# A recurrent layer on one core: two per-channel products taken off VectorE, and the last two turns of its pipeline merged into one interleaved tail

## The chip, the cores and the metric

The program runs on one core of one Trainium2 chip. TensorE (PE) multiplies matrices into PSUM banks, VectorE (DVE), ScalarE (ACT) and GpSimd (POOL) work elementwise on SBUF tiles and PSUM banks, SyncE (SP) issues most of the transfers. Each engine runs its own list of instructions strictly in order and waits on semaphores for the others. The metric is the device time in microseconds (us) of one execution; lower is better.

## The reference, cut to what matters

Two layers follow each other: a cross-attention with a feed-forward network, and a recurrent layer in the manner of RWKV. Only the second is changed. For each of 16 batches with 128 positions and 256 channels (32 heads of 8):

```
xa  = ln(x);  sx = shift(xa) - xa
xxx = tanh((xa + sx * maa_x) @ maa_w1)            # 5 x 32 columns: the mixing network
xm_j = xa + sx * (maa_stack_j + xxx_j @ maa_w2_j) # j = k, w, v, r, g
w = exp(-exp(time_decay + tanh(xw @ td_w1) @ td_w2));  r, k, v, g = projections
per step:  a = k (x) v;  out = r . (u * a + s);  s = a + w * s
og = groupnorm(out);  x1 = x + (og * g) @ Wo
xc = ln(x1);  sx2 = shift(xc) - xc
xk2, xr2 = xc + sx2 * ffn_maa_k, xc + sx2 * ffn_maa_r
result = x1 + sigmoid(xr2 @ Wfr) * (relu(xk2 @ Wfk)**2 @ Wfv)
```

The part `r . (u * a)` of a step is `v` times the sum over a head of `u * r * k`; the kernel computes it apart from the state, as a bonus.

## The kernel before

The attention takes the first 265 us, the feed-forward network runs to about 341 us, and the recurrent layer fills the rest. The layer works on groups of two batches (`GB = 2`), so 8 groups (`NG = 8`); a tile of a group is 128 channels by 2 halves (`EB`) by 256 positions (`N`).

`iterations` runs turns c = -1 to 9. In a turn every engine calls its `run(x, e, f, m, t)`, with five groups in different stages: `x` (c+2) is loaded, `e` (c+1) is normalised and gets its mixing input, `f` (c, the front) is mixed and projected, `m` (c-1, the middle) is scanned, `t` (c-2) goes through the output stages. The text below calls turn c "turn c". At the edges groups are missing: turn 1 has no `t`, turn 7 no `e`, turn 8 only `m` = 7 and `t` = 6, turn 9 only `t` = 7. The order within a turn is written out by hand, once for each engine; the semaphore waits are the only coupling.

What the text speaks of, in the order in which it comes in a turn on its engine:

- **DVE** (`vector`): `scan(0)` (four scans, L1259, then one product by r, "rs", L1262), four `z` products (`mix`, L1248), the bonus product (L1272), `reciprocal` (L1276), two more `z`, the normalising product `on` (L1284), the gate product `gs` (L1289), `scan(1)`, statistics and residual sum `x1`, `scan(2)`, for `e` the shift `sx` (L1226) and **`mixin` = sx * maa_x + xa** (L1236, two instructions), for `t` the shift `sx2`, `xk` and `xr` (L1316), `scan(3)`, the final sum `og` (L1321), the last two `z`, for `f` **`ruk` = r * u * k** (L1327, two instructions), and for `t` the output product `y` (L1333).
- **PE** (`tensor`): for `t` the centring (L1000), the mixes of `f` (L964), the variance (L1011), for `m` the bonus sum over `headsum` (L1019) and the gate projection, the spreading of the inverse deviation (L1035), projections of `f` between the four head sums `sums(i)` of `m` (L984), the output projection `Wo`, transposes, `project` by `Wr` (L971), then `mixing(e)` (L949, L951: `maa1` on `mixin`), `Wfk` (L1070), `sums(3)`, `Wfr` and `Wfv` (both L991). A float32 matrix product is shown as two records, each with its weight load.
- **POOL** (`gpsimd`): `mixed` (z + xa, L885), `gated` (L912), `key_value(i)` (L900 a small copy, L901 the product that a scan works on; units 2 and 3 for `m`, 0 and 1 for `f`), the powers for the deviations, and last `out` = y + x1 (L926).
- **ACT** (`scalar`): evacuations and nonlinear functions; `mixing_tanh(e)` waits for `mixing(e)`, and the decay `ewd` of the next scan comes behind it.
- **SP** (`sync`): the rows of v are broadcast by 16 transfers a turn (`g_vbc`), on which `key_value` waits.

All tiles of the output stages (`cent`, `sq`, ..., `y`) and their banks T6 and T7 exist once, so two groups can't be in these stages at a time.

## Time and profile before

| | |
|---|---|
| median of 3 runs | 701.28 us (697.77 to 709.01) |
| the profiled execution | 700.24 us |
| its span, first to last instruction | 697.3 us |
| mean granted clock of TensorE | 0.926 of full |
| busy: PE / DVE / ACT / POOL | 79% / 76% / 49% / 44% |
| stretch 411.46 to 599.85 us (second unit of turn 2 to that of turn 7) | 5 turns of 37.7 us |
| final `og` sum of group 7 ends | 657.29 us |

The profiled execution took 2.94 us more than its span; that lies before the first and behind the last instruction. In the timelines a line gives start, length, engine, source line, operation, output and inputs; "x8" merges eight instructions of a kind, and the bracket says how long the engine was idle before it and what released it. The granted clock is given as a share of full: 1.00 is TensorE's upper level of 2.4 GHz, 0.50 its lower level of 1.2 GHz.

### The profile page before, as it was taken

How to read it: one execution, taken by the hardware profiler on the slowest of the kernel's cores; microseconds unless marked ns; L12 is line 12 of the kernel's file. 1: busy time of each engine (PE TensorE's matmuls, PEld its weight loads, DVE VectorE, ACT ScalarE, POOL GpSimd, SP SyncE). 2: the span in 40 equal slices, each digit the busy share in tenths (PEclk: the TensorE clock that was granted, in tenths of full speed). 3: DMA queues.
4: the chain of work that ended last, by engine and by line, in shares of the span. 5: the costliest groups of instructions: out<-in, count | busy, mean ns of one | idle time of the engine just before them, and what ended most of it. 6: DMA issues, size and time to landing. Idle time of an engine off the chain costs nothing. (4 is left out here: it accounts for less than half of the span.)

```text
span 697.3 us, 11409 instructions
## 1 busy us (share of the span) xinstructions
PE 551.0 (79%) x3728; PEld 291.0 (42%) x3728; DVE 529.8 (76%) x1050; ACT 339.6 (49%) x648; POOL 305.3 (44%) x355
## 2 busy tenths in 40 slices
PE   2489998999888989878687697978898888975634
PEld 1223333333333323333254364645665555653423
DVE  6677998899887884476237899998989999888621
ACT  4114887888876878532232244434444352423222
POOL 4344456545653102233027464755565564553110
PEclk9999999999998999999779999999999999988766
DMA  7755657785658736471217636244352616171000
GB/s 221 222 132 127 155 149 185 202 183 156 185 159 200 198 99 184 126 199 55 62 24 128 95 58 104 64 75 94 49 120 41 112 14 108 33 120 31 0 15 15
DMA packets 97114, 78.44 MB, mean 112 GB/s; under 512 B 11521, under 2 KB 91937, under 8 KB 97057
## 3 DMA queue, kind: packets, MB, share of 16 engines
q1 hardware_dynamic: 92576, 71.44, 44.8%
q10 hardware_dynamic: 4480, 6.29, 3.3%
q8 instruction: 30, 0.49, 0.3%
q14 instruction: 28, 0.22, 0.1%
HBM read 31.30 MB, written 29.36 MB: 87 GB/s over the span
## 5 line engine op out<-in xcount | busy, mean ns | idle before, releaser
L282 DVE TENSOR_REDUCE mx<-bank 128x2 f32<-128x512 f32 x256 | 168.3, 684 | 36.3 <-PE bank L154 31.5
L227 ACT ACTIVATE prob<-bank 128x512 f32<-128x512 f32 x256 | 147.4, 603 | 47.4 <-PE bank L161 44.1
L154 PE MATMUL bank<-KS,QS 48*128 48x256 bf16 x512 | 102.2, 296 | 30.0 <-DVE mx L282 10.7
L161 PE MATMUL bank<-QS,KS 50*128 50x256 bf16 x512 | 99.1, 283 | 0.8 <-ACT prob L227 0.6
L176 PE MATMUL bank<-prob,VA 128*32 128x256 f32 x1024 | 85.6, 407 | 0.4 <-ACT prob L227 0.4
L885 POOL TENSOR_TENSOR g_xm<-g_z,g_xa 128x256 f32<-128x256 f32 x80 | 53.8, 698 | 68.7 <-DVE g_z L1248 68.7
L1259 DVE TENSOR_TENSOR_SCAN g_S<-bank,g_a 128x256 f32<-128x256 f32 x128 | 77.5, 665 | 4.0 <-POOL g_a L901 4.0
L154 PEld LDWEIGHTS bank<-KS,QS 48*128 48x128 bf16 x512 | 30.1, 96 | 113.3 <-DVE mx L282 69.9
L901 POOL TENSOR_TENSOR g_a<-g_vbc,g_k 128x1016 f32<-128x1016 f32 x32 | 75.9, 2372 | 0.0
L343 POOL TENSOR_TENSOR parts<-rest,zero 128x512 bf16<-128x512 f32 x16 | 16.7, 1042 | 104.7 <-DVE rest L308 104.7
L1262 DVE TENSOR_TENSOR g_S<-g_S,g_r 128x1024 f32<-128x1024 f32 x32 | 59.5, 1859 | 1.1
L351 POOL TENSOR_SCALAR xn<-xpe,mv,rstd 128x128 f32<-128x128 f32 x52 | 40.7, 794 | 1.4
L1248 DVE SCALAR_TENSOR_TENSOR g_z<-bank,g_vec,g_sx 128x256 f32<-128x256 f32 x80 | 34.1, 475 | 7.3 <-PE bank L964 6.9
L984 PE MATMUL bank<-g_S,g_headsum 128*32 128x256 f32 x256 | 21.8, 415 | 17.5 <-DVE g_S L1262 17.5
L161 PEld LDWEIGHTS bank<-QS,KS 50*128 50x128 bf16 x512 | 29.4, 95 | 10.3 <-ACT prob L227 7.2
L176 PEld LDWEIGHTS bank<-prob,VA 128*32 128x32 f32 x1024 | 20.4, 109 | 29.1 <-issue 22.1
L1070 PE MATMUL bank<-g_xk,g_Wfk 128*128 128x256 f32 x64 | 19.5, 457 | 12.3 <-DVE g_xr L1316 12.3
L548 POOL TENSOR_TENSOR f_cn<-f_ctx,f_rden 128x512 f32<-128x512 f32 x8 | 10.1, 1266 | 40.7 <-DMA f_q<-q_scratch 40.7
L934 PE MATMUL bank<-ident,g_xn 128*128 128x128 f32 x64 | 12.1, 320 | 18.9 <-ACT g_xn L1086 18.9
L246 ACT ACTIVATE qkvT<-bank,ln_consts 128x256 f32<-128x256 f32 x32 | 16.2, 561 | 21.9 <-PE bank L195 21.9
L900 POOL COPY g_a<-g_s 128x8 f32<-128x8 f32 x32 | 8.2, 257 | 41.4 <-DMA g_vbc<-g_v 41.4
L195 PE MATMUL bank<-ident,xn 128*128 128x128 f32 x64 | 13.1, 340 | 16.2 <-DVE xn L301 14.4
(146 smaller groups left out, 1076.3 us busy)
## 6 DMA issues: line engine op xcount, KB each, us to landing
g_vbc<-g_v SPq DMA_DIRECT2D x128, 128.0 KB, 3.9
raw_scratch<-raw SPq DMA_DIRECT2D x16, 512.0 KB, 3.3
stack_scratch<-parts SPq DMA_DIRECT2D x32, 192.0 KB, 2.9
QS<-stack_scratch SPq DMA_DIRECT2D x32, 192.0 KB, 3.7
KS<-stack_scratch SPq DMA_DIRECT2D x32, 192.0 KB, 4.5
xin<-in_x_ctx ACTq DMA_DIRECT2D x16, 256.0 KB, 3.1
stack_scratch<-parts SPq DMA_DIRECT2D x32, 128.0 KB, 2.8
q_scratch<-qkvT SPq DMA_DIRECT2D x16, 128.0 KB, 3.3
```

The source lines that it names most:

```text
L154: m = nc.tensor.matmul(SM[s % 2][:, a * T:(a + 1) * T], QS[b.slot][rows, 2 * tp + a, qb * 128:(qb + 1) * 128], KS[b.slot][rows, 2 * tp + a ...
L161: m = nc.tensor.matmul(SC[u % 2][:, a * T:(a + 1) * T], KS[cur.slot][rows, 2 * tp + a, kb * 128:(kb + 1) * 128], QS[cur.slot][rows, 2 * tp ...
L176: last = nc.tensor.matmul(VB[tp // 2][32 * j:32 * j + 32, (tp % 2) * T:(tp % 2 + 1) * T], VA[prev.slot][:, kb, 2 * tp + a + NTILE * hh, :] ...
L227: nc.scalar.activation(prob[u % NPROB][:, :, :].rearrange("p a t -> p (a t)"), SC[u % 2][:, :], ACT.Exp, scale=1.0 / math.sqrt(D0)).then_i ...
L282: nc.vector.tensor_reduce(mx[:, qb, NTILE * hh + 2 * tp:NTILE * hh + 2 * tp + 2], SM[hh][:, :].rearrange("p (a t) -> p a t", a=2), AX_X, A ...
L351: last = nc.gpsimd.tensor_scalar(xn[:, j, :], xpe[x.slot][:, j, :], mv[:, j, 0:1], rstd[:, j:j + 1], ALU.subtract, ALU.mult)
L885: nc.gpsimd.tensor_tensor(bl(xm[mix][f.slot][:, eb, :]), bl(mix_buffer(f, i)), xa[f.slot][:, eb, :, 1:L1 + 1], ALU.add).then_inc(s["xm"], 1)
L901: nc.gpsimd.tensor_tensor(a4[:, :, :, 1:L1], v4[:, :, :, 0:L1 - 1], key, ALU.mult).then_inc(s["kv"], 1)
L984: last = nc.tensor.matmul(pair(STATE)[H1 * j:H1 * j + H1, jq, :], headsum[:, hb, 0:H1], SS[i % 2][:, j, :], start=(hb == 0), stop=(hb == E ...
L1248: nc.vector.scalar_tensor_tensor(mix_buffer(f, i), mix_bank(f, i), v(f"stack{kind}", eb), sx[f.slot][:, eb, :], ALU.add, ALU.mult).then_in ...
L1259: last = nc.vector.tensor_tensor_scan(SS[i % 2][:, j, :], pair(DECAY)[:, hb, :], aS[i % 2][:, j, :], 0.0, ALU.mult, ALU.add)
L1262: nc.vector.tensor_tensor(SS[i % 2][:, :, :], SS[i % 2][:, :, :], rT[m.slot][:, hb:hb + 1, :].broadcast_to((128, JH, N)), ALU.mult).then_i ...
```

## The change

1. **Mixing network on scaled weights.** At the start DVE computes `maa1x` = maa_x * maa_w1 (and `headsum_u` = u * headsum), four small products behind the attention. `mixing(e)` no longer reads `mixin`: it adds `maa1` on xa and `maa1x` on sx in the bank. The tile `mixin` and its two DVE instructions a turn are gone; PE has 8 products (16 records) in place of 4 (8 records).
2. **The bonus with u in its weights.** `ruk` is now r * k, one POOL instruction over 128x512, between `mixed(8, 10)` and `key_value(1, f)`; the bonus sum uses `headsum_u`. The two DVE instructions (L1327) are gone.
3. **Merged last turns.** Turns 8 and 9 of all engines but SP are replaced by a written order in which the stages of group 6 (`AHEAD`) and group 7 (`LAST`) alternate. Group 7 gets tiles and banks of its own: tiles that are free by then (`xm`, `z`, `ew`, `xn`, `xa`, `sx`, `kT`, `vT`, `rT`, `x_in`) and the two mixing banks, and the first set of norm tiles. The four scans of group 7 stand close together now, and its `key_value(2)` and `(3)` come ahead of `gated` of group 6.

The stages that were written inside `run` are functions of their own now; in turns up to 7 their order is as before, but for points 1 and 2. The core of the diff:

```diff
-            pe.wait_ge(s["mixin"], e.n + 1)
+            pe.wait_ge(s["xa"], e.n + 1)
             for eb in range(EB):
-                nc.tensor.matmul(feat(e)[:, 0:N], maa1[:, eb, 0:128], mixin[:, eb, :], start=(eb == 0), stop=(eb == EB - 1))
+                nc.tensor.matmul(bl(feat(e)[:, 0:N]), maa1[:, eb, 0:128], xa[e.slot][:, eb, :, 1:L1 + 1], start=(eb == 0), stop=False)
+            pe.wait_ge(s["sx"], e.n + 1)
             for eb in range(EB):
-                last = nc.tensor.matmul(feat(e)[0:DM, N:2 * N], maa1[:, eb, 128:160], mixin[:, eb, :], start=(eb == 0), stop=(eb == EB - 1))
+                nc.tensor.matmul(feat(e)[:, 0:N], maa1x[:, eb, 0:128], sx[e.slot][:, eb, :], start=False, stop=(eb == EB - 1))
+            for eb in range(EB):
+                nc.tensor.matmul(bl(feat(e)[0:DM, N:2 * N]), maa1[:, eb, 128:160], xa[e.slot][:, eb, :, 1:L1 + 1], start=(eb == 0), stop=False)
+            for eb in range(EB):
+                last = nc.tensor.matmul(feat(e)[0:DM, N:2 * N], maa1x[:, eb, 128:160], sx[e.slot][:, eb, :], start=False, stop=(eb == EB - 1))
             last.then_inc(s["maa"], 1)
...
             mixed(8, 10)
+            if f:
+                need(pool, s["cb"], f.n)
+                pool.wait_ge(s["evac"], f.n * PJ + J_R + 1)
+                nc.gpsimd.tensor_tensor(cols(ruk), cols(rT[f.slot]), cols(kT[f.slot]), ALU.mult).then_inc(s["ruk"], 1)
...
+    usual = Output(cent, sq, on, gated, sd, rg, x1, xn2, xa2, sx2, xk, xr, kk, th2, y, T6, T7, 1)
+    final = Output(xm[0][0], xm[1][0], xm[2][0], xm[3][0], z[0][0:GB * H1, 0:L1], z[1][0:GB * H1, 0:L1], ew, xn, xa[0], sx[0],
+                   kT[0], vT[0], rT[0], x_in[0], x_in[1], MIX[0], MIX[1], 0)
...
+        def everything():                # tensor
+            iterations(pe, run)
+            bonus(LAST); centred(AHEAD); gates(LAST); variance(AHEAD)
+            sums(LAST, 0); sums(LAST, 1); spread(AHEAD); sums(LAST, 2); sums(LAST, 3)
+            centred(LAST); projected(AHEAD); variance(LAST); output_features(AHEAD)
+            spread(LAST); projected(LAST); keys(AHEAD); receptance(AHEAD)
+            output_features(LAST); values(AHEAD); keys(LAST); receptance(LAST); values(LAST)
...
+        def everything():                # vector
+            iterations(dve, run)
+            scan(LAST, 0); bonus(LAST); scan(LAST, 1); inverse(AHEAD); scan(LAST, 2)
+            normalised(AHEAD); gates(LAST); scan(LAST, 3); summed(LAST); residual(AHEAD)
+            inverse(LAST); output_offset(AHEAD); normalised(LAST); shifted(AHEAD)
+            residual(LAST); output_offset(LAST); shifted(LAST); output(AHEAD); output(LAST)
...
+        def everything():                # gpsimd
+            iterations(pool, run)
+            key_value(2, LAST); key_value(3, LAST); gate(AHEAD); deviation(AHEAD)
+            gate(LAST); deviation(LAST); output(AHEAD); output(LAST)
...
+        def everything():                # scalar
+            iterations(act, run)
+            squares(AHEAD); gate_tanh(LAST); deviations(AHEAD); scaled(AHEAD); squares(LAST)
+            deviations(LAST); output_norm(AHEAD); scaled(LAST); output_affine(AHEAD); output_norm(LAST)
+            squared_keys(AHEAD); output_affine(LAST); receptance_tanh(AHEAD)
+            squared_keys(LAST); receptance_tanh(LAST)
```

In the last four blocks several calls are drawn together on a line; in the file each has its own. `sums(LAST, i)` and `projected` are L984 and the L991 product by `Wo`; `keys`, `receptance`, `values` are the products by `Wfk`, `Wfr`, `Wfv`.

## Rows read from the trace of the kernel before

**Rows 1.** Busy time by stretch: stretch, length, then PE, PEld, DVE, ACT, POOL, PE clock.
```profile
411.46:599.85 188.39, 157.36 (x820) 106.41 (x820) 174.05 (x291) 79.20 (x156) 106.59 (x120) 0.95 0.43 75
...
657.29:697.30 40.01, 19.41 (x70) 14.43 (x68) 7.29 (x17) 9.76 (x17) 4.68 (x5) 0.69 0.04 13
```

**Rows 2.** Timeline of turn 6 on DVE and POOL: start, length, engine, line.
```profile
578.66 2.95 DVE L1316 SCALAR_TENSOR_TENSOR g_xr<-g_sx2t,g_vec,g_xa 128x256 f32<-128x256 f32 x2
...
578.79 2.54 POOL L901 TENSOR_TENSOR g_a<-g_vbc,g_k 128x1016 f32<-128x1016 f32 x1
...
589.66 0.69 DVE L1333 SCALAR_TENSOR_TENSOR g_y<-g_th,bank 128x512 f32<-128x512 f32 x1 [0.73 <-issue]
...
591.24 1.26 POOL L926 TENSOR_TENSOR g_out<-g_y,g_x 128x512 f32<-128x512 f32 x1
...
592.73 1.23 DVE L1262 TENSOR_TENSOR g_S<-g_S,g_r 128x1024 f32<-128x1024 f32 x1
...
598.52 0.81 DVE L1284 TENSOR_TENSOR g_on<-g_cent,bank 128x256 f32<-128x256 f32 x2 [0.60 <-PE bank L1035]
```

**Rows 3.** Timeline of turn 6 on PE.
```profile
573.77 3.68 PE L971 MATMUL bank<-g_xm,g_Wr 128*128 128x256 f32 x8 [0.34 <-ACT g_xa L1103]
...
578.20 1.13 PE L949 MATMUL bank<-g_mixin,g_maa 128*128 128x256 f32 x4 [0.18 <-ACT g_r L1172]
...
579.26 1.05 PE L951 MATMUL bank<-g_mixin,g_maa 128*32 128x256 f32 x4
...
581.67 1.99 PE L1070 MATMUL bank<-g_xk,g_Wfk 128*128 128x256 f32 x8 [1.36 <-DVE g_xr L1316]
...
585.27 0.64 PE L984 MATMUL bank<-g_S,g_headsum 128*32 128x256 f32 x8 [1.61 <-DVE g_S L1262]
```

**Rows 4.** Timeline of turn 4: mixing, `xr`, first `key_value`, last head sums.
```profile
503.75 1.13 PE L949 MATMUL bank<-g_mixin,g_maa 128*128 128x256 f32 x4 [0.18 <-ACT g_r L1172]
...
504.76 0.88 DVE L1316 SCALAR_TENSOR_TENSOR g_xr<-g_sx2t,g_vec,g_xa 128x256 f32<-128x256 f32 x2
...
505.25 2.58 POOL L901 TENSOR_TENSOR g_a<-g_vbc,g_k 128x1016 f32<-128x1016 f32 x1
...
509.29 0.64 PE L984 MATMUL bank<-g_S,g_headsum 128*32 128x256 f32 x8 [1.51 <-DVE g_S L1262]
```

**Rows 5.** Groups by form over the span: count, busy, mean ns, idle before.
```profile
L1327 DVE SCALAR_TENSOR_TENSOR g_ruk<-g_r,g_vec,g_k 128x256 f32<-128x256 f32 x16 | 11.8, 775 | 0.2 <-ACT g_r L1172 0.2
...
L912 POOL TENSOR_TENSOR g_gated<-g_on,g_gs 128x512 f32<-128x512 f32 x8 | 10.1, 1264 | 23.5 <-ACT g_on L1137 23.5
...
L1236 DVE SCALAR_TENSOR_TENSOR g_mixin<-g_sx,g_vec,g_xa 128x256 f32<-128x256 f32 x16 | 7.0, 482 | 0.3
```

**Rows 6.** Timeline of turn 3 on PE: `Wr` projection, last head sums.
```profile
461.87 1.99 PE L971 MATMUL bank<-g_xm,g_Wr 128*128 128x256 f32 x8 [0.34 <-ACT g_xa L1103]
...
473.38 0.64 PE L984 MATMUL bank<-g_S,g_headsum 128*32 128x256 f32 x8 [1.61 <-DVE g_S L1262]
```

**Rows 7.** Timeline of turn 1 on DVE and POOL: its first and last unit.
```profile
372.00 2.33 POOL L901 TENSOR_TENSOR g_a<-g_vbc,g_k 128x1016 f32<-128x1016 f32 x1
...
373.19 2.22 DVE L1262 TENSOR_TENSOR g_S<-g_S,g_r 128x1024 f32<-128x1024 f32 x1
...
394.86 3.12 DVE L1262 TENSOR_TENSOR g_S<-g_S,g_r 128x1024 f32<-128x1024 f32 x1
```

**Rows 8.** Timeline of DVE behind the attention, where the setup products will stand.
```profile
264.89 0.69 DVE L654 TENSOR_TENSOR f_res<-bank,f_q 128x512 f32<-128x512 f32 x1 [2.10 <-PE bank L570]
```

**Rows 9.** Timeline of the last two turns, 8 and 9.
```profile
629.48 1.23 DVE L1262 TENSOR_TENSOR g_S<-g_S,g_r 128x1024 f32<-128x1024 f32 x1
...
635.35 2.43 DVE L1259 TENSOR_TENSOR_SCAN g_S<-bank,g_a 128x256 f32<-128x256 f32 x4
...
656.60 0.69 DVE L1321 TENSOR_TENSOR g_og<-bank,g_og 128x512 f32<-128x512 f32 x1 [0.86 <-PE bank L984]
...
683.81 3.78 PE L1070 MATMUL bank<-g_xk,g_Wfk 128*128 128x256 f32 x8 [3.71 <-DVE g_xr L1316]
```

More of the change, by code:

```diff
@@ L435 @@
 EARLY = 2
+@dataclass
+class Output:
+    cent: object
+    sq: object
+    on: object
+    gated: object
+    sd: object
+    rg: object
+    x1: object
+    xn2: object
+    xa2: object
+    sx2: object
+    xk: object
+    xr: object
+    kk: object
+    th2: object
+    y: object
+    bank6: object
+    bank7: object
+    norm: int
 class Pair:
@@ new lines, in gates, with spread, projected @@
+        def gates(m):
+            pe.wait_ge(s["evac"], m.n * PJ + J_V + 1)
+            project(m, MIX_G, w["Wg"], PROJ_B, "projg")
+        def spread(t):
+            o = stage(t)
+            pe.wait_ge(s["vg"], t.n + 1)
+            for b in range(GB):
+                r = slice(H1 * b, H1 * b + H1)
+                last = nc.tensor.matmul(spread_banks(o)[b], hsel[r, :], o.rg[r, :], start=True, stop=True)
+            last.then_inc(s["rb"], 1)
+        def projected(t):
+            o = stage(t)
+            pe.wait_ge(s["gated"], t.n + 1)
+            to_positions(o.gated, w["Wo"], o.bank7, "wo")
@@ new lines, in output_features, with keys @@
+        def output_features(t):
+            o = stage(t)
+            to_features(o.xn2, o.bank6, "normed2", t.n, "feat2")
+        def keys(t):
+            o = stage(t)
+            pe.wait_ge(s["xk"], t.n + 1)
+            for ob in range(EB):
+                for eb in range(EB):
+                    last = nc.tensor.matmul(pair(o.bank7)[:, ob, :], w["Wfk"][:, eb, ob * 128:(ob + 1) * 128], o.xk[:, eb, :],
+                                            start=(eb == 0), stop=(eb == EB - 1))
+            last.then_inc(s["kkp"], 1)
@@ L954, in run, with receptance, values @@
+        def receptance(t):
+            o = stage(t)
+            to_positions(o.xr, w["Wfr"], o.bank6, "rrp")
+        def values(t):
+            o = stage(t)
+            pe.wait_ge(s["kk"], t.n + 1)
+            to_positions(o.kk, w["Wfv"], o.bank7, "fvp")
         def run(x, e, f, m, t):
@@ L1031, in run @@
             if t:
-                pe.wait_ge(s["vg"], t.n + 1)
-                for b in range(GB):
-                    r = slice(H1 * b, H1 * b + H1)
-                    last = nc.tensor.matmul(RB[b], hsel[r, :], rg[r, :], start=True, stop=True)
-                last.then_inc(s["rb"], 1)
-            sums(0)
+                spread(t)
+            if m:
+                sums(m, 0)
             if f:
@@ L1045, in run @@
             if t:
[L1046 to L1048 removed]
+                projected(t)
+            if m:
+                sums(m, 1)
             if f:
@@ L1066, in run @@
             if t:
-                pe.wait_ge(s["xk"], t.n + 1)
-                for ob in range(EB):
-                    for eb in range(EB):
-                        last = nc.tensor.matmul(pair(T7)[:, ob, :], w["Wfk"][:, eb, ob * 128:(ob + 1) * 128], xk[:, eb, :],
-                                                start=(eb == 0), stop=(eb == EB - 1))
-                last.then_inc(s["kkp"], 1)
-            sums(3)
-            if t:
-                to_positions(xr, w["Wfr"], T6, "rrp")
-                pe.wait_ge(s["kk"], t.n + 1)
-                to_positions(kk, w["Wfv"], T7, "fvp")
-        return {NPAIR: [lambda: features(first)], NPAIR + 1: [lambda: mixing(first)]}, lambda: iterations(pe, run)
+                keys(t)
+            if m:
+                sums(m, 3)
+            if t:
+                receptance(t)
+                values(t)
+        def everything():
+            iterations(pe, run)
+            bonus(LAST)
+            centred(AHEAD)
+            gates(LAST)
+            variance(AHEAD)
+            sums(LAST, 0)
+            sums(LAST, 1)
+            spread(AHEAD)
+            sums(LAST, 2)
+            sums(LAST, 3)
+            centred(LAST)
+            projected(AHEAD)
+            variance(LAST)
+            output_features(AHEAD)
+            spread(LAST)
+            projected(LAST)
+            keys(AHEAD)
+            receptance(AHEAD)
+            output_features(LAST)
+            values(AHEAD)
+            keys(LAST)
+            receptance(LAST)
+            values(LAST)
+        return {NPAIR: [lambda: features(first)], NPAIR + 1: [lambda: mixing(first)]}, everything
     def scalar(act):
@@ L1134, in run @@
             if t:
[L1135 to L1138 removed]
+                scaled(t)
             if f:
```

475 lines of the change are left out of this document (290 added, 185 removed).

## The prediction

> **What bounds the kernel now.** I read the busy times by stretch first, then the timelines of single turns engine by engine, because the chain of waits reaches back only 15 us. In the five full turns DVE is busy 174.05 of 188.39 us (92%), PE 84%, POOL 57% [rows 1]. In the last 40.01 us nothing is crowded: DVE 7.29, PE 19.41, at 0.69 of the full clock. There one group walks alone through a chain of dependent steps. So two limits: DVE's order in turns 2 to 6, latency in turns 8 and 9.
>
> DVE is not simply full. In turn 6 the two `xr` products take 2.95 us, where turn 4 shows 0.88; POOL's `key_value(0)` starts at 578.79, before the second of them [rows 2]. PE then waits: `Wfk` stands 1.36 us idle for `xr`, the last head sums another 1.61 for the product by r, and `Wfr`, `Wfv` and DVE's `y` follow PE rigidly; `y` (589.66) stood idle for PE although `ruk` was already done [rows 2, 3]. In turn 4 `xr` ended before `key_value(0)` began (505.25), and its last head sums came 5.54 us after its mixing, against 7.07 us in turn 6 [rows 3, 4].
>
> **Point 1, mixin.** Removed: 2 x 0.48 us of DVE work in seven full or partial turns and once at the opening [rows 5]. What it is worth is read where PE waits. Without it `xr` of turn 6 would start at 577.86 and end at 578.7, before 578.79, so 0.8 + 2.07 = 2.9 us earlier than now. But PE gets 8 more records. Four cost 1.06 us to the next group, eight 1.99 [rows 3]; I take 1.65 (bounds 1.6 and 2.1). Mixing now ends at 580.31, then 581.95; `Wfk` follows at once, 1.9 us to the head sums: 583.8 in place of 585.27. DVE's product by r is done by 582.4. Gain **1.5 us**, set by PE, not the 2.9 of DVE. Three turns (2, 5, 6) have this pattern: 4.5 us. Turn 4 had no collision: 503.75 + 3.7 + 1.9 = 509.3 against 509.29 [rows 4], gain **0**. In turn 3 the `Wr` projection ran at the upper clock (1.99 us for eight against 3.68), so mixing, freed from its wait on `mixin`, can start at 464.5 and PE is ready at 470.2; DVE is ready at 473.3 - 2.9 = 470.5, against 473.38: gain **2.8** [rows 3, 6]. Turns 2 to 6: 7.3 us.
>
> Turn 1 has no `t`. Without `mixin` the last product by r starts 0.8 us earlier, ahead of the `key_value(0)` that stretched it from 1.23 to 3.12 [rows 2, 7]: gain 0.8 + 1.9 = **2.7**; PE's longer mixing ends at the same time as this product. I take 2.6.
>
> Losses: the opening mixing runs on an idle PE at the lower clock; eight more records, half of them hidden, cost 1.8 us by the 3.68 for eight [rows 3], less the 0.9 of `mixin`: **-0.7** (0 to -2). The mixing of turn 0 ends 1.6 us later, and ACT's decay for the first scan stands behind its tanh: the scan starts some 0.3 us later. The four products of the setup, each no larger than the 128x256 of [rows 5] and so below 0.5 us, fall in 2.10 us in which DVE waits for the feed-forward's first product [rows 8]: 0; without that cover up to 2 us.
>
> **Point 2, ruk.** Removed: 0.78 us x 2 a turn on DVE; added: one POOL instruction, nearest row `gated` of the same form, 1.26 us [rows 5]. DVE gains **0**: behind `ruk` it waits for PE's `Wfv` anyway, and with less before it it just waits longer. POOL is not the bound, but queued behind `ruk` are `key_value(1)` and `out`. `out` ends at 592.50 and DVE's product by r starts at 592.73 [rows 2]; POOL's chain from the last `z` grows by 1.26 less 0.5 of contention with the old `ruk`, so this product will find POOL at work and wait 0.5 us. Behind it DVE has 0.60 us of idle time before `on` [rows 2], which PE sets; that cover takes the 0.5: **0** (bounds 0 and -0.6 a turn). In turn 1 there is no cover: `key_value(1)` started at 372.00 and will start at 373.2, and DVE's first product by r, which wants to start at 373.4 and was stretched to 2.22 by it [rows 7], waits for it to end at 375.4: **-1.2** (+0.5 if DVE comes first, -2.3 as the worst). `cb` needs `ruk` 3 us later than it comes: 0.
>
> The Trainium skill (GPSIMD Engine Reference, Engine selection) says elementwise arithmetic belongs on VectorE, since GpSimd takes about twice as long for two inputs. By it `ruk` would cost 1.9 us on POOL, and each turn would lose another 0.1 to 0.6 us; the row of `gated` gives 1.3 times, which decides here.
>
> Body: 7.3 + 2.6 - 0.7 - 1.2 = 8.0; the tight spots (0.1 us at each `on`) leave **7.7 us**.
>
> **Point 3, merged tail.** Turn 7 is left alone (0). *To the final `og`:* from the end of the first product by r of group 7 (630.71) DVE has three units of 2.43 + 1.23 = 3.7 us, and four short instructions of 0.7 to 0.8 each (`y` and `on` are such) [rows 2, 9]; 11.0 + 3.0. `key_value(2)` is ready to start at 629.6, runs behind the product by r, ends at 633.0; `key_value(3)` starts behind the second scan and ends at 637.4, before its scan at 641. So POOL holds nothing up, and the 4.7 us from 630.71 to the second scan at 635.35 shrink to 0.7. With head sums at the lower clock (1.1) the final `og` starts at 645.9 in place of 656.60: **+10.7** (8 to 11).
> *From there:* now 26.5 us from the end of this sum to `Wfk` at 683.81 and 13.5 more to the end [rows 9]. Interleaving puts group 6 in the way. Following each queue by the durations of turn 9: `spread(LAST)` waits on PE behind `output_features(AHEAD)` about 2.3 us, ACT's `scaled` and `output_norm` cost no more, `values(AHEAD)` ends before `xk` of group 7 is there. I get `Wfk` of group 7 at 675.1 with every PE group at the lower clock until then: **-2.2** (0 to -9: three groups of eight at 3.1 us standing wholly in the path). *The end:* `Wfk` took 3.78 us [rows 9] where the upper clock gives 1.99 [rows 3], and `Wfr` follows it; PE is busier just before than it was, so part of this comes back: **+1.0** (0 to 3). Tail: **9.5 us**.
>
> **Sum.** 700.24 - 7.7 - 9.5 = 683.0 for the profiled execution; the median shown stands 1.0 above it, so **684.0 us**.
>
> **Rivals.**
> A. *PE takes DVE's place.* In turn 6 its clock is at the lower level in `Wr` [rows 3]. For it: PE becomes the bound between mixing and `y`, so a fall there counts in full (1.8 us for eight records), where DVE's wait hid it before. The body gives 1.5; 701.3 - 1.5 - 9.5 = 690.3. Chance 0.22.
> B. *Heads of queues in the tail.* One late step (PE's `output_features`, ACT's `scaled`) holds both groups in turn; with the -9 above as the bound and -6 as its middle, 689 us. Against it: the engines stand idle for half of the last 40 us. 0.12.
> C. *The port.* POOL's `ruk`, `key_value(1)` and `out` stand back to back, and DVE's two-input products wait for a whole POOL instruction. If the product by r falls behind each time by 1.3 us beyond its cover, turns 1 to 6 lose 7: 691. That this is how the collision goes is seen at 578.66 [rows 2]. 0.08. The Trainium skill (SBUF — State Buffer, Who interferes with whom) states the same: whichever of the two starts first has the shared port for the whole instruction. Here products with one input in a bank run through it unharmed.
> D. *Slower.* The low clock spreads over mixing and `Wfk` in each of turns 2 to 6: 24 records at 0.46 in place of 0.23 us [rows 3] cost 5.5 us a turn, 27.5 in five, against the 17.2 gained: 711.6 us. It decides from the point where about 15 of these records a turn run at 1.2 GHz. Against it: mixing itself ran at the upper level in turns 4 and 6 [rows 3, 4]. 0.04.
> That point 1 does nothing since the bank is freed late is in A.
>
> **How the numbers follow.** Forecast 0.50 (679 to 689), better than that 0.04 (the clock stays up in the tail), A 0.22, B 0.12, C 0.08, D 0.04. What a measurement can tell from no change is 2%, here below 687.3 or above 715.3. Of the forecast's 0.50, 0.46 lies below 687.3, with the 0.04 and some 0.10 of A, B and C: faster 0.60; slower 0.03 (D with more on top); 0.37 between. Range: tail 6 to 12, body 0 to 10, mostly not together: 676 to 693.
>
> **What will show it.** In turns 2 to 6: `xr` at 0.88 us, no idle time of PE before `Wfk`, the last head sums 5.5 to 5.7 us after mixing starts. The first product by r stretched to about 1.7 us, and `on` still waiting for PE. The period falls from 37.7 to 36.2 us. In turn 1 the first product by r ends over 1 us later relative to its scan. Final `og` of group 7 some 11 us nearer to its first scan, and 39 to 41 us from it to the end. It is wrong if the period stays above 37.2 (A, C), or if from the final `og` to the end passes more than 43 us (B).

## The result, and the profile after

The changed kernel takes **674.12 us** (median of 4 runs, 670.5 to 683.83), the kernel before 699.52 us (4 runs, 696.72 to 709.01): ratio **0.964**, 95% interval 0.957 to 0.972. That is 25.4 us; the forecast had a gain of 17.2, a time of 684.0 us and a range from 676 us. The direction was right, the size was not. Of the 9.9 us between 684.0 and 674.12, 8.2 are gain that the forecast did not have, and 1.8 come from its base, the 701.28 us that the kernel before showed at first.

The profiled execution after is the 683.83 us one, a slow one of this kernel (as those of e1 and e8 below are of theirs). Its attention part, which the change leaves alone, lasted 10.5 us longer than in the trace before (the first `g_sx` of the recurrent layer starts at 349.58, before at 339.08), so only stretches counted from that `g_sx` are compared. All of them together are shorter by 25.8 us:

| stretch of the recurrent layer | before | after | gain | forecast |
|---|---|---|---|---|
| first `g_sx` to the first scan ("the opening") | 31.64 | 28.33 | +3.3 | -0.7 |
| to the second scan of turn 2 | 40.74 | 40.24 | +0.5 | +1.4 |
| five full turns, to the second scan of turn 7 | 188.39 | 178.23 | +10.2 | +7.0 |
| to the end of the final `og` of group 7 | 57.44 | 46.39 | +11.05 | +10.7 |
| to the end of the span | 40.01 | 39.23 | +0.8 | -1.2 |

The same two windows as [rows 1], of the changed kernel (stretch, length, then PE, PEld, DVE, ACT and POOL busy, granted clock, DMA share, GB/s):

```profile
418.15:596.38 178.23, 162.30 (x860) 110.67 (x860) 155.57 (x271) 79.07 (x156) 109.13 (x125) 0.98 0.45 80
642.77:682.00 39.23, 24.27 (x92) 18.66 (x92) 11.30 (x27) 11.54 (x22) 5.57 (x7) 0.76 0.04 14
```

DVE fell from 92% to 87% of the five turns, PE rose from 84% to 91%, and the granted clock from 0.95 to 0.98. In the last stretch it rose from 0.69 to 0.76. Turn 6 of the changed kernel on DVE and POOL, the lines that answer to [rows 2]:

```profile
577.10 0.88 DVE L1479 SCALAR_TENSOR_TENSOR g_xr<-g_sx2t,g_vec,g_xa 128x256 f32<-128x256 f32 x2
...
578.00 2.34 POOL L930 TENSOR_TENSOR g_a<-g_vbc,g_k 128x1016 f32<-128x1016 f32 x1
...
586.03 0.69 DVE L1491 SCALAR_TENSOR_TENSOR g_y<-g_th,bank 128x512 f32<-128x512 f32 x1 [2.21 <-issue]
...
588.44 1.27 POOL L946 TENSOR_TENSOR g_out<-g_y,g_x 128x512 f32<-128x512 f32 x1
589.10 1.70 DVE L1430 TENSOR_TENSOR g_S<-g_S,g_r 128x1024 f32<-128x1024 f32 x1
595.12 0.75 DVE L1450 TENSOR_TENSOR g_on<-g_cent,bank 128x256 f32<-128x256 f32 x2 [0.61 <-PE bank L1088]
```

`xr` takes 0.88 us and ends (577.98) before `key_value(0)` begins. The first product by r is stretched to 1.70 behind `out`, and `on` still finds 0.61 us of idle time ahead of it. And PE, answering to [rows 3]:

```profile
573.13 1.99 PE L1031 MATMUL bank<-g_xm,g_Wr 128*128 128x256 f32 x8 [0.34 <-ACT g_xa L1240]
...
575.87 1.13 PE L1017 MATMUL bank<-g_xa,g_maa 128*128 128x256 f32 x4
...
578.69 1.02 PE L1024 MATMUL bank<-g_sx,g_maa1x 128*32 128x256 f32 x4
579.64 1.99 PE L1105 MATMUL bank<-g_xk,g_Wfk 128*128 128x256 f32 x8
581.64 0.64 PE L1042 MATMUL bank<-g_S,g_headsum 128*32 128x256 f32 x8
```

PE has no idle time from mixing to the last head sums, which come 5.77 us after mixing started (forecast: 5.5 to 5.7). But `Wr` takes 1.99 us, where it took 3.68.

### The profile page after: what moved, and what is told of

Its sections match the earlier page's. It is cut to its first block, busy times and chain, and to the rows that moved or that the text cites. A ratio compares the mean times of both kernels' runs of the same rounds, so it can differ in the third digit from the quotient of the medians.

```text
span 682.0 us, 11505 instructions
## 1 busy us (share of the span) xinstructions
PE 565.5 (83%) x3792; PEld 299.6 (44%) x3792; DVE 504.2 (74%) x1022; ACT 337.2 (49%) x646; POOL 313.1 (46%) x363
## 4 chain that ended last, share of the span: by engine, by line
PE 49%; DVE 16%; POOL 12%; issue 11%; ACT 6%; DMA 4%; SPq 1%; POOLq 0%; DVEq 0%; ACTq 0%
PE bank L177 7%; PE bank L155 7%; PE bank L1031 5%; PE bank L1049 5%; DVE g_S L1427 4%; POOL xn L352 4%; PE bank L162 2%; DVE mx L283 2%; PE bank L1128 2%; PE bank L1059 2%; PE bank L196 2%; PE bank L1105 2%; POOL parts L346 2%; PE bank L202 2%; PE bank L204 2%
## 5 line engine op out<-in xcount | busy, mean ns | idle before, releaser
L155 PE MATMUL bank<-KS,QS 48*128 48x256 bf16 x512 | 105.9, 307 | 29.1 <-DVE mx L283 7.9
L162 PE MATMUL bank<-QS,KS 50*128 50x256 bf16 x512 | 103.2, 298 | 0.6 <-ACT prob L228 0.3
L177 PE MATMUL bank<-prob,VA 128*32 128x256 f32 x1024 | 90.5, 428 | 0.4 <-ACT prob L228 0.4
L1430 DVE TENSOR_TENSOR g_S<-g_S,g_r 128x1024 f32<-128x1024 f32 x32 | 61.6, 1926 | 1.1
L162 PEld LDWEIGHTS bank<-QS,KS 50*128 50x128 bf16 x512 | 30.7, 98 | 12.5 <-ACT prob L228 7.4
L573 POOL TENSOR_TENSOR f_cn<-f_ctx,f_rden 128x512 f32<-128x512 f32 x8 | 10.2, 1280 | 42.9 <-DMA f_q<-q_scratch 42.9
L1128 PE MATMUL bank<-g_th,g_maa 32*128 32x256 f32 x128 | 21.1, 404 | 3.6 <-DVE g_z L1502 2.1
L657 ACT ACTIVATE f_ge<-bank,f_vec 128x512 f32<-128x512 f32 x16 | 10.1, 684 | 26.0 <-PE bank L618 26.0
```

Source lines behind the costliest of these rows:

```text
L155: m = nc.tensor.matmul(SM[s % 2][:, a * T:(a + 1) * T], QS[b.slot][rows, 2 * tp + a, qb * 128:(qb + 1) * 128], KS[b.slot][rows, 2 * tp + a ...
L162: m = nc.tensor.matmul(SC[u % 2][:, a * T:(a + 1) * T], KS[cur.slot][rows, 2 * tp + a, kb * 128:(kb + 1) * 128], QS[cur.slot][rows, 2 * tp ...
L177: last = nc.tensor.matmul(VB[tp // 2][32 * j:32 * j + 32, (tp % 2) * T:(tp % 2 + 1) * T], VA[prev.slot][:, kb, 2 * tp + a + NTILE * hh, :] ...
L1128: last = nc.tensor.matmul(mix_bank(f, i), maa2[r, eb * 128:(eb + 1) * 128], th5[r, :], start=True, stop=True, tile_position=(DM * mix, 0))
L1430: nc.vector.tensor_tensor(SS[i % 2][:, :, :], SS[i % 2][:, :, :], rT[m.slot][:, hb:hb + 1, :].broadcast_to((128, JH, N)), ALU.mult).then_i ...
```

## The experiments

Sixteen runs were made; e1 and e16 are the changed kernel again, e15 is the kernel before. A "turn" counts from its second scan to that of the next turn. Matmuls are counted as the traces' records, two for a product. "Ratio" is against the kernel before on the same chip, with its 95% interval; the last three columns are read from each kernel's own trace: the five turns and the opening in us, and how often the granted clock fell below 0.97 in the five turns, by windows of 5 us, neighbouring windows counted as one (before: 5, after: 2).

| kernel | median us | ratio | five turns | opening | falls |
|---|---|---|---|---|---|
| e1 the change again | 676.46 | 0.966 (0.956 to 0.976) | 180.82 | 29.55 | 3 |
| e2 point 1 undone | 692.99 | 0.994 (0.990 to 0.998) | 192.04 | 29.53 | 5 |
| e3 point 2 undone | 672.71 | 0.964 (0.956 to 0.972) | 176.28 | 29.51 | 2 |
| e4 point 3 undone | 686.71 | 0.984 (0.976 to 0.993) | 178.59 | 29.79 | 2 |
| e5 before, mixing twice | 699.17 | 1.002 (0.998 to 1.006) | 187.82 | 34.70 | 4 |
| e6 change, half the mixing | 675.24 | 0.969 (0.964 to 0.975) | 176.66 | 28.15 | 3 |
| e7 before, no collision | 690.17 | 0.993 (0.989 to 0.997) | 180.28 | 31.74 | 3 |
| e8 change, `key_value(2)` first | 668.27 | 0.957 (0.950 to 0.963) | 170.41 | 29.65 | 0 |
| e9 point 1 alone | 680.96 | 0.977 (0.966 to 0.989) | 178.45 | 28.33 | 2 |
| e10 e8 with `spread` first | 667.18 | 0.955 (0.945 to 0.966) | 171.32 | 25.31 | 0 |
| e11 e8 with ruk on DVE | 668.96 | 0.955 (0.945 to 0.966) | 170.79 | 28.33 | 1 |
| e12 e8 with another tail | 662.81 | 0.947 (0.937 to 0.957) | 170.73 | 29.97 | 0 |
| e13 before, gap filled | 695.86, one run | | 185.94 | 29.31 | 4 |
| e14 change, gap not filled | 677.83, one run | | 178.20 | 33.49 | 2 |
| e15 before again | 697.76, one run | | 184.24 | 32.90 | 4 |
| e16 change, third trace | 675.78, one run | | 178.17 | 28.33 | 2 |

The times of e13 to e16 are single executions, and on their chip the kernel before took 697.76 us in one execution and 711.85 in another; nothing is read from these four times, only from the traces.

**The change, and each point undone (e1 to e4).** In e1 nothing is edited. e2 puts `mixin` back, its two instructions on DVE and the eight matmuls on it:

```
-            pe.wait_ge(s["xa"], e.n + 1)
...
-            pe.wait_ge(s["sx"], e.n + 1)
...
+            pe.wait_ge(s["mixin"], e.n + 1)
+            for eb in range(EB):
+                nc.tensor.matmul(feat(e)[:, 0:N], maa1[:, eb, 0:128], mixin[:, eb, :], start=(eb == 0), stop=(eb == EB - 1))
...
```

e3 takes `ruk` off POOL and gives it back to DVE behind `mix(8, 10)`, with `headsum` in `bonus`. e4 lets `iterations` run to NG + 2 on every engine and drops the merged order.

> The changed kernel itself, a second time, as the measure for the three kernels beside it. If the high clock of its turns and of its opening is a trait of the kernel (theory T), the granted clock of the recurrent layer's turns 3 to 6 is again at 1.0 nearly throughout, the periods of turns 3 to 7 are again 35.2 to 35.7 us, and from the first g_sx to the first scan again 28 us. If the clock was luck of one execution (rival L), stretches at 0.5 to 0.7 show up in the full turns again and the periods come to 36 us or more, with a gain over before of some 18 us as the forecast had it. Time 674 us by T, 680 or more by L.

> Point 1 alone undone: VectorE makes mixin again and the mixing network runs on it with 8 matmuls. Theory T (the matmuls added and the waits removed keep TensorE's clock up): the dips of the clock in the turns come back, the period rises from 35.2 to 37 or more, and the opening loses its 3 us; 674 + 14 = 688 us. Rival V (VectorE's work alone counts, two instructions of 0.48 us a turn and the collision with POOL behind them): 674 + 9 = 683 us, with the clock of the turns still at 1.0. By the steps of the forecast, 7.3 + 2.6 - 0.7, it is also 683.

> Point 2 alone undone: VectorE makes ruk again, in two instructions of 0.78 us a turn. By the forecast its time lies in VectorE's wait for Wfv ahead of y (2.21 us idle in turn 6 of the changed kernel), so the periods stay at 35.2 us, and turns 1 and 2 win 1 to 2 us together, as key_value(1) starts earlier: 673 us. Rival: VectorE's time is the bound after all and each turn loses up to 1.6 us, 8 in five: 682 us.

> Point 3 alone undone: the last groups' output stages run one after the other in turns 8 and 9, as before. Expected 674 + 12 = 686 us: 11 us more from the second scan of turn 7 to the final og, and 1 us more from there to the end. If the merged order cost time behind the final og (the heads of queues, rival B of the forecast), the loss of undoing it is below 11 in all.

Measured against 0.966: point 1 is worth 0.028 of 698 us, some 19 us (12 to 27 by the two intervals); point 2 nothing clear of the noise (0.964 without it, with an uncertainty of 9 us); point 3 0.018, some 12 us (4 to 22). For point 3 the traces are sharper than the times: to the final `og` e4 took 57.5 us where the changed kernel took 46 to 47, and 40.0 from there to the end where it took 38 to 39. They also show what point 2 costs. The shortest turn is 35.21 to 35.25 us in the three traces of the changed kernel (after, e1, e16) and 35.00 in e3. e1's turns are a mixture between the two theories: 35.60, 36.46, 36.67, 35.24, 36.85. In the 36.85 one, `Wr` ran at the lower clock and `y` came that much later (PE, then DVE, of e1):

```profile
575.16 3.68 PE L1031 MATMUL bank<-g_xm,g_Wr 128*128 128x256 f32 x8 [0.35 <-ACT g_xa L1240]
...
589.67 0.69 DVE L1491 SCALAR_TENSOR_TENSOR g_y<-g_th,bank 128x512 f32<-128x512 f32 x1 [2.21 <-issue]
```

From the second scan of the turn, `y` starts at 24.87 us with `Wr` at 1.99 and at 26.49 with 3.68: 1.6 us for eight records at half the clock. That is near the price that the forecast used for rival A (1.8). It doesn't rest on e1 alone: turn 5 of e4 took 36.85 us with `Wr` at 3.68. In e2 four of the five turns have the collision and take 38.2 to 40.0 us, turn 2 has not and takes 36.17. DVE, then POOL, of e2 in turn 4:

```profile
504.27 2.96 DVE L1479 SCALAR_TENSOR_TENSOR g_xr<-g_sx2t,g_vec,g_xa 128x256 f32<-128x256 f32 x2
...
504.37 2.58 POOL L931 TENSOR_TENSOR g_a<-g_vbc,g_k 128x1016 f32<-128x1016 f32 x1
```

POOL begins 0.1 us after `xr` did, during the first of its two instructions, and holds the second until it is done: 2.96 us for 0.88. Turn 6, the one of 40.02 us, has a fall of the clock in `Wfr` (3.58 us) on top. Neither theory was right alone: the collision, the work of `mixin` and the clock all have a part in the 19 us.

**Clock or VectorE? (e5, e6, e7).** e5 issues mixing's eight matmuls of the kernel before twice. e6 leaves out the eight on `xa` in the changed kernel. e7 is the kernel before with two lines more on POOL:

```
             key_value(3, m)
+            if t:
+                pool.wait_ge(s["xk"], t.n + 1)
             key_value(0, f)
```

> The kernel before, with its eight matmuls of the mixing network issued twice (the second pass overwrites the first with the same values): 16 matmuls as in the changed kernel, but VectorE still makes mixin. By the trace of before, xr and the product by r behind it set the last head sums, and in turn 3 the period was 38.45 us although Wr ran at the upper clock; the second pass fits into PE's idle 1.36 and 1.61 us. Theory V (VectorE and the collision set the period there): period 38 us still, 698 us. Rival T (the gain of point 1 is the clock that more matmuls hold up): fewer dips of the clock and a period of 36 us, 688 us.

> The changed kernel with the eight matmuls on xa left out of the mixing network, so that it adds up sx alone: 8 matmuls as before, without mixin on VectorE. It tells whether the added matmuls keep the clock of Wr up (rival T) or the missing waits do (theory W: PE no longer stands idle for xr and the product by r). By T the dips come back in each of turns 2 to 6, as in the kernel with mixin, and those periods are 36.7 us or more: 680 us or more. By W the clock of these turns stays at 1.0 nearly throughout, and the period stays at 35.2 (VectorE's product by r ended 0.05 us before the head sums began): 674 us.

> The kernel before, with POOL waiting for xk and xr before key_value(0): the collision alone is taken away, mixin and everything else stay. If the collision is 2.07 of the 2.9 us that VectorE won a turn, xr is 0.88 us in every turn, the scan starts 2.07 us earlier, its product by r then stands up to 0.8 us behind key_value(0), and the periods of turns 2, 3, 5 and 6 fall by 1.3 to 2.1: 698 - 6.5 = 691.5 us. If the collision is only a sign and something else sets the last head sums, the period stays at 38.

e5 brings nothing (1.002): in the kernel before, DVE sets the last head sums, and more matmuls don't change that. e7 brings the turns from 38.0 to 35.95 us with a wait *added*. DVE and POOL of e7 in turn 5:

```profile
540.43 0.88 DVE L1318 SCALAR_TENSOR_TENSOR g_xr<-g_sx2t,g_vec,g_xa 128x256 f32<-128x256 f32 x2
...
541.52 2.34 POOL L901 TENSOR_TENSOR g_a<-g_vbc,g_k 128x1016 f32<-128x1016 f32 x1
```

So 2.05 of the 2.8 us that a turn gains are the collision, shown apart from everything else; the Trainium skill (SBUF — State Buffer, Who interferes with whom) has it that the loser waits for the whole instruction, and the rows of e2 above agree. The fourth product by r, which I expected to lose up to 0.8 us to the later `key_value(0)`, ended with a duration of 1.26, so e7 gained the full 2.05 in each turn that has the collision. The expected total (691.5) came out at 690.17; by the ratio that is 5 us, with an interval of 2 to 8.

e6 went as theory W had it for the period (35.23 to 35.58) and nearly so for the clock: 3 falls with 8 matmuls, against 2 or 3 with 16 (after, e1, e16). With `mixin` it falls 4 or 5 times, with 8 matmuls (before, e2, e15) as with 16 (e5, 4), and 3 times where `mixin` stays and the collision is gone (e7). So it is the waits of PE, more than the number of matmuls, that go with the falls. Over all traces, `Wr` took over 3 us in 17 of the 30 turns of the kernels with `mixin` and in 13 of the 60 without it. Where the clock falls in e6, it costs nothing. In turn 5 of e6 `Wr` ran at the lower clock, and the last head sums still came 20.48 us after the scan, as in turn 6 of the change (20.49):

```profile
529.25 3.58 PE L1027 MATMUL bank<-g_xm,g_Wr 128*128 128x256 f32 x8 [0.34 <-ACT g_xa L1236]
...
537.76 0.64 PE L1038 MATMUL bank<-g_S,g_headsum 128*32 128x256 f32 x8
```

With 8 matmuls fewer PE has the slack to hide it; with 16 it has none, and a fall in `Wr` shows (e1).

**Point 1 alone (e9).** It has the work of the kernel before with `mixin` gone and the rest as it was.

> Point 1 alone: mixin gone and maa1x in its place, but ruk on VectorE and the output stages of the last two groups one after the other, as before. With the collision and mixin's time gone, VectorE's product by r of the fourth unit ends 2.9 us earlier in each turn that had the collision, so the periods are 35.2 to 35.6 us as with all three points, and the scan of turn 1 follows as in the kernel with ruk put back: 697 - 13 = 684 to 686 us. If point 2 carries a part of the body's gain, the periods are 36 us or more, 690 us.

The turns are 35.15, 36.61, 35.04, 36.61 and 35.04 us: the whole gain of the body without point 2. The two long ones have `Wr` at 3.68 us, the short ones at 1.99, while DVE's product by r of the fourth unit starts 19.2 us after the scan in all five. Expected were 684 to 686 us, measured 680.96, with an interval that takes in both.

**The opening (e13 to e16).** e13 puts four matmuls on `xa`, overwritten afterwards, into PE's gap ahead of mixing in the kernel before; e14 lets all 16 of the changed kernel wait for `sx`:

```
             pe.wait_ge(s["xa"], e.n + 1)
+            pe.wait_ge(s["sx"], e.n + 1)
```

> The kernel before, with four matmuls on xa (written over afterwards) issued by PE while it waits for sx and mixin. The opening, from the first g_sx to the first scan, took 31.6, 34.7 and 31.7 us in three kernels with mixin on the order of before, and 28.2 to 30.0 in nine without mixin. If work in PE's gap ahead of mixing keeps the clock up (theory G), the stretch at 0.50 in the opening is 5 us or shorter and the opening 29 us. If the gap has nothing to do with it (rival), 31.6 us or more.

> The changed kernel, but all 16 matmuls of mixing wait for sx, so that PE stands idle ahead of them as it did before. By theory G (filling the gap keeps the clock up) the opening comes to 31 us; by the rival it is 28.3 to 29.8 + 1 for the four matmuls that are no longer hidden. In the turns PE was 0 us idle there, so the periods stay at 35.2.

> The kernel before itself, once more with a profile, for the scatter of its opening: 31.6 us if the low clock between mixing and Wk is a trait of it, anything from 28 to 35 if it is luck. In the turns, xr at 2.95 us and periods of 38 us in four of five.

> The changed kernel, a third time with a profile, for the same reason: opening 28.3 to 29.6 us if it is a trait, and periods of 35.2 us but for turns in which Wr falls to the lower clock, which have 36.5 to 36.9.

The first three windows of 5 us from the first `g_sx`, in e14 (columns as above):

```profile
338.96:343.96 5.00, 4.17 (x10) 2.76 (x11) 0.75 (x3) 0.00 (x0) 0.00 (x0) 0.50 0.39 121
343.96:348.96 5.00, 3.79 (x16) 1.65 (x14) 0.45 (x2) 0.64 (x2) 0.00 (x0) 0.80 0.17 42
348.96:353.96 5.00, 4.52 (x12) 2.67 (x12) 2.99 (x10) 0.00 (x0) 4.29 (x8) 0.54 0.00 0
```

The same windows in e16, where the gap is filled:

```profile
341.94:346.94 5.00, 3.76 (x20) 2.00 (x20) 0.74 (x3) 0.64 (x2) 0.00 (x0) 1.00 0.40 112
346.94:351.94 5.00, 3.96 (x18) 2.06 (x14) 3.44 (x10) 0.05 (x1) 3.83 (x7) 0.89 0.19 51
351.94:356.94 5.00, 4.62 (x10) 3.34 (x11) 1.00 (x3) 2.45 (x4) 2.22 (x5) 0.50 0.00 0
```

And the start of mixing on PE, first in e14:

```profile
339.79 2.05 PE L1018 MATMUL bank<-g_xa,g_maa 128*128 128x256 f32 x4 [1.47 <-DVE g_sx L1411]
341.63 1.91 PE L1020 MATMUL bank<-g_sx,g_maa1x 128*128 128x256 f32 x4
```

In e16:

```profile
341.13 1.03 PE L1017 MATMUL bank<-g_xa,g_maa 128*128 128x256 f32 x4
342.68 1.13 PE L1020 MATMUL bank<-g_sx,g_maa1x 128*128 128x256 f32 x4 [0.52 <-DVE g_sx L1411]
```

In e13, on the kernel before:

```profile
341.02 1.32 PE L949 MATMUL bank<-g_xa,g_maa 128*128 128x256 f32 x4
343.52 1.13 PE L952 MATMUL bank<-g_mixin,g_maa 128*128 128x256 f32 x4 [1.18 <-DVE g_mixin L1239]
```

Where PE stands idle for `sx` or `mixin` in one piece (1.47 us in e14, 2.30 in the trace before), mixing runs at the lower clock, in e14 nearly throughout and in the trace before in its second half (1.91 us for four records); where the four matmuls on `xa` break the gap up, what follows them runs at the upper one. The opening is 33.49 us unfilled against 28.33 filled in the change, and 31.64 and 32.90 against 29.31 (filled) in the kernel before. These are single executions, but both pairs go the same way. The Trainium skill (TensorE: Matmul & The Clock Gate, HAM oscillation) speaks of idle gaps that bring the clock down, and these rows agree in direction only: the gaps of its example are longer than these, and in e14 the low level had begun before the gap (the feed-forward's last product, from 335.22, already took 3.10 us where the upper clock gives 1.88). It had begun before the gap in e16 too (3.01 us), but there the clock was up again for mixing.

The other traces bear this out in part. The gap is in one piece in seven of them. In five (before, e5, e7, e14, e15) some of mixing ran at the lower clock, and the opening took 31.64 to 34.70 us; the two exceptions are e2 (29.53) and e6 (28.15, with half the matmuls). It is broken up or filled in eleven. In all of them mixing ran at the upper clock behind the first four matmuls, and the opening took 25.31 to 29.97 us. Sorted by the mean granted clock of the opening, all eighteen fall into line, with `mixin` or without, but for e6 and its half mixing:

| mean granted clock | opening, us | traces |
|---|---|---|
| 1.00 | 25.31 | e10 |
| 0.88 | 28.33 | after, e9, e11, e16 |
| 0.82 to 0.83 | 28.15 to 29.97 | e1, e2, e3, e4, e6, e8, e12, e13 |
| 0.68 to 0.74 | 31.64 to 34.70 | before, e5, e7, e14, e15 |

So the length of the opening follows its clock. The broken gap goes with a high one, and it isn't the whole cause. When the low stretch begins differs from one execution to the next. (The text on e13 ahead of it gives 28.2 to 30.0 us for the kernels without `mixin`; that leaves out e10, and e2 is missing among those with it.)

**Versions beyond both (e8, e10, e11, e12).** e8 swaps two steps on POOL in each turn:

```
+            if m:
+                key_value(2, m)
             if t:
                 gate(t)
-            if m:
-                key_value(2, m)
```

e10 adds `spread(LAST)` ahead of `output_features(AHEAD)` on PE; e11 adds the edit of e3 instead. e12 moves in e8, on PE, `projected(AHEAD)` ahead of `sums(LAST, 3)` and `spread(LAST)` directly behind `variance(LAST)`; on DVE `output_offset(AHEAD)` ahead of `inverse(LAST)`.

> The changed kernel, with key_value(2) ahead of gated on POOL instead of behind it. In turn 6 of the changed kernel the second product by r took 3.01 us, as it stood behind key_value(2) (563.21 to 565.54); POOL was idle 1.55 us before gated. With key_value(2) in that idle time, VectorE waits for gated only, until about 3.3 us after its scan: product by r ends 1.0 us earlier in each turn, and so does all behind it until the mixing network. Wo then waits for gated 0.0 to 0.3 us. Period 35.2 to 34.2, some 6 us in all: 668 us. If PE is the bound in that half of the turn too, 674.

> key_value(2) ahead of gated, and PE's spread(LAST) ahead of output_features(AHEAD) in the merged tail. Rival B of the forecast, the head of a queue: in the changed kernel spread(LAST) was ready for 2.7 us behind output_features(AHEAD). The reciprocal ended at 644.74 in the kernel with key_value(2) ahead, spread began 647.06: 1.8 to 2.3 us less from the final og to the end, 38.0 to 36.2; 668 - 2 = 666 us. If another wait takes its place (output_features of group 6 late, and with it values ahead of the last keys), no gain, 668.

> key_value(2) ahead of gated, and ruk back on VectorE. Between the fourth head sums and y VectorE stands idle for PE 2.21 us with ruk on POOL and 0.73 us with ruk on VectorE (1.56 us of work); PE sets y in both. So the periods stay at 34.0, the first product by r is 1.23 in place of 1.7 us, and turns 1 and 2 start 1 to 2 us earlier as POOL has less: 667 us. If the move of ruk does free something, 34.6 and 671.

> key_value(2) ahead of gated, and the tail in another order: on PE projected(AHEAD) ahead of the last head sums of group 7, and variance and spread of group 7 with nothing of group 6 before them; on VectorE the offset of group 6 ahead of the reciprocal of group 7. The first on of group 7 then comes at 645.9 (Wo at the lower clock delays the last head sums by 2 us) or 643.9 (Wo at the upper clock) in place of 647.67, and all of group 7 behind it: 668 - 2 to - 3.8 = 664 to 666 us. If Wo ahead of the head sums costs more than it clears away, 669.

e8 is 6 to 8 us faster than the change by its median, though the intervals of the ratios overlap; its periods show it clearly, 34.01 to 34.29 us where no trace of the change has one below 35.2. POOL, then DVE, of e8 in turn 5:

```profile
521.50 2.34 POOL L930 TENSOR_TENSOR g_a<-g_vbc,g_k 128x1016 f32<-128x1016 f32 x1
523.79 1.28 POOL L937 TENSOR_TENSOR g_gated<-g_on,g_gs 128x512 f32<-128x512 f32 x1
...
524.73 1.42 DVE L1430 TENSOR_TENSOR g_S<-g_S,g_r 128x1024 f32<-128x1024 f32 x1
```

`key_value(2)` now runs beside the scan and `gated` follows it; the second product by r waits for what is left of `gated` and takes 1.42 us where it took 3.01. In e10 the stretch from the final `og` to the end fell from 38.03 (e8) to 36.15 us, as expected, but 667.18 against 668.27 us is less than the scatter. e11 is the same as e8 within its interval; its shortest turn takes 33.77 us against 34.01, nearly the same cost of point 2 as in e3. e12's tail after the final `og` took 33.79 us; `Wo` ahead of the head sums did run at the lower clock (3.78 us) and cost 1.64 before it (47.16 against 45.52), so 2.6 us net. Its `spread` of group 7 on PE:

```profile
636.10 0.54 PE L1088 MATMUL bank<-g_z,g_hsel 32*128 32x128 f32 x4 [1.45 <-DVE g_z L1441]
```

And in the change, behind `output_features` of group 6:

```profile
653.92 1.12 PE L1002 MATMUL bank<-ident,g_xn 128*128 128x128 f32 x4 [3.85 <-ACT g_xn L1223]
654.96 0.80 PE L1088 MATMUL bank<-g_z,g_hsel 32*128 32x128 f32 x4
```

In e12 it comes 7.1 us after the final `og` ended (629.01), in the change 12.2 (642.77). **e12, at 662.81 us and 0.947, has the lowest time of all**, though its interval overlaps those of e8, e10 and e11. Compared with e1 on their own ratios that is 0.02 below; the two intervals, from different chips, touch.

## Why the prediction was wrong in size

**Right, with their numbers.** `xr` at 0.88, no idle time of PE ahead of `Wfk`, head sums 5.77 us after mixing starts (5.5 to 5.7), the first product by r at 1.70 (1.7), `on` with 0.61 of cover (0.6): the mechanism of the turns. Point 2 nothing clear of noise by run (e3, e11), and by row a loss of 0.23 us a turn, inside the bounds given (0 and -0.6). `ruk` took 1.27 us on POOL as the row of `gated` said (1.26), not the 1.9 estimated from the Trainium skill (GPSIMD Engine Reference, Engine selection). But the factor of 1.3 that the prediction set against the "about twice" of the Trainium skill compares unlike instructions: POOL's one product with DVE's two scaled ones of 0.48. Like for like, the 128x512 `TENSOR_TENSOR` of `sx2` took DVE 0.68 us where `gated` took POOL 1.26, and 128x1024 took 1.23 where POOL's 128x1016 took 2.34: 1.9 times both. The final `og` 11.05 us nearer (10.7). 39.2 us from it to the end (39 to 41), though by other terms than those of the sum.

**The sum.** The trace gained 25.8 us for 17.2. The terms that were off: the opening by 4.0, the five turns by 3.2, the end of the tail by 2.0, the way to the final `og` by 0.4, and turn 1 the other way by 0.9.

**The five turns, +10.2 for +7.0.** The step that failed is the one that took `Wr` at the lower clock in turns 2, 5 and 6 because the trace before shows it there [rows 3]. Turn by turn:

| turn | forecast | gained | `Wr` after |
|---|---|---|---|
| 2 | 1.5 | 1.15 | 3.47 |
| 3 | 2.8 | 3.22 | 1.99 |
| 4 | 0 | 0.21 | 1.99 |
| 5 | 1.5 | 2.76 | 1.99 |
| 6 | 1.5 | 2.82 | 1.99 |

Where `Wr` stayed low (turn 2) the term held; where it rose in a turn with the collision (3, 5, 6), DVE's whole 2.9 us came through. In turn 4 there was no collision to lose, and a fall of the clock in `Wk` (3.46 us) took 0.46 of what `mixin` gave. The clock of a stretch was taken as a property of the turn. It isn't: in the traces of the change, e1, e3 and e16 `Wr` took 1.99 in 15 of 20 turns and 3.3 or more in 5; in before and e15 it took 1.99 in 3 of 10 and 3.1 or more in 7. With the waits gone the clock falls less often (the column of falls; in e8, with a shorter turn still, not at all), and e1 shows that the price is real when one does land (36.85). Rival A was thus true of single turns: 1 in this trace, 3 in e1, 1 in e16, none in e3.

There is a second error behind it that points the other way: one trace's count of collisions was taken for the kernel's. The trace before had four collisions in five turns and 188.39 us, e15 two and 184.24, e13 three and 185.94. What decides is which engine starts first, POOL with the small copy ahead of `key_value(0)` or DVE with `xr`. Both outcomes in the trace before, first turn 6:

```profile
578.64 0.20 POOL L900 COPY g_a<-g_s 128x8 f32<-128x8 f32 x1 [4.02 <-DMA g_vbc<-g_v]
578.66 2.95 DVE L1316 SCALAR_TENSOR_TENSOR g_xr<-g_sx2t,g_vec,g_xa 128x256 f32<-128x256 f32 x2
```

And turn 4:

```profile
504.76 0.88 DVE L1316 SCALAR_TENSOR_TENSOR g_xr<-g_sx2t,g_vec,g_xa 128x256 f32<-128x256 f32 x2
504.82 0.47 POOL L900 COPY g_a<-g_s 128x8 f32<-128x8 f32 x1 [4.11 <-DMA g_vbc<-g_v]
```

In turn 6 the copy starts 0.02 us before `xr`, `key_value(0)` stands ready and DVE's second instruction loses. In turn 4 the copy starts 0.06 us after `xr` and waits itself: it takes 0.47 us for 0.20, `key_value(0)` starts at 505.25 as the first of DVE's two ends, and it is POOL that pays, with 2.58 us for 2.34. This sorts all 25 turns with `mixin` and no added wait (before, e2, e5, e13, e15): in 16 the copy starts 0.01 to 0.20 us before `xr`, and all have the collision; in 9 it starts 0.02 to 0.21 us after, and none has it. The copy waits for the broadcast of v, so the moment at which a transfer arrives decides 2.05 us. The prediction read turn 4 otherwise, with `xr` over before 505.25; it ended at 505.64. Without `mixin` `xr` starts 0.9 us earlier, and the copy came 0.68 us or more after its start in each of those 60 turns; none has the collision.

The two errors nearly cancel in the mean. The five turns took 186.3 us over the two traces of the kernel before (the one shown and e15) and 179.1 over the three of the change (after, e1, e16): 7.2 less, by an excess of the first trace and a gain from the clock that were both not in the sum.

**The opening, +3.3 for -0.7.** The largest miss, and a step that failed in its mechanism. The forecast charged mixing's added records at the lower clock on an idle PE, 1.8 us less 0.9. They ran at the upper clock (1.03 to 1.13 us for four in the trace after), and the granted clock of the opening was 0.88 where it had been 0.73. It didn't ask what the half on `xa`, issued in PE's gap, does to that clock. With the gap broken up the clock stayed up, by e13 and e14, with the reserve given there. The sum had a slip as well: 1.8 less 0.9 is 0.9, not the 0.7 it wrote.

**Turn 1, +0.5 for +1.4.** The last product by r went as forecast (1.23). The first came out worse: it took 3.18 us behind `key_value(1)`, which `ruk` pushed to 380.14, and in turn 2 again 3.46. e3, without `ruk` on POOL, took 39.42 us for this stretch, e1 42.79, but the clock differs between them too, so the term of `ruk` isn't separated. The +0.5 itself owes something to the trace before (40.74 us; e15 took 38.91): in the mean of the same traces turn 1 lost 1.7 us.

**The tail.** Behind the final `og`, `Wfk` of group 7 came 28.96 us later (forecast 28.7: 26.5 and 2.2). The *end* was mis-sized: from there 10.3 us, not 12.5, as all three last groups ran at the upper clock:

```profile
671.73 1.99 PE L1105 MATMUL bank<-g_k,g_Wfk 128*128 128x256 f32 x8 [1.44 <-DVE g_v L1479]
673.56 1.89 PE L1049 MATMUL bank<-g_Wfr,g_v 128*128 128x256 f32 x8
675.28 1.89 PE L1049 MATMUL bank<-g_Wfv,g_r 128*128 128x256 f32 x8
```

**The rivals.** B, heads of queues, was real but small: e10 took out the one at `spread` and got 1.9 us in the trace. (Its 689 us don't follow from the sum: with -6 for -2.2 it is 687.9.) C, the port, did not cost what `ruk` gave it (e3, e11), though its mechanism is the strongest in this kernel: e7 and e8 each gain by moving one POOL instruction. D did not occur. The range was too narrow at its lower end: it took in no gain from the clock but for a chance of 0.04, and the clock is in three of the four misses.

What stays open: why the low stretch begins where it does in one execution and not in the next, and so how much of the 3 us of the opening belongs to the change in the mean of many runs. The total is open to some 5 us for the same reason. Over the same two and three traces the recurrent layer gained 20.0 us (opening 3.5, turn 1 -1.7, five turns 7.2, to the final `og` 9.7, from there 1.3), and the medians differ by 25.4, with an interval of 20 to 30; no trace shows where the rest lies.

## What to carry to other kernels

Find which POOL instruction lies beside a DVE instruction with two inputs in SBUF, look which of the two starts first and by how little, and move or delay the POOL one. Here an added wait (e7) won 2 us a turn and a swap of two steps (e8) 1.2, without any work removed. Don't carry the clock of a stretch from one trace into a forecast of a kernel whose idle gaps differ: sum with both levels for each group of matmuls on the path, and keep both as ends of the range. A gap of PE can be worth filling with work that could also be done later.
